# Two post-norm layers on one core: the second layer's block 0 prepared inside the experts' last units, with shifts per four heads

**Profiler page.** One profiled execution on the slowest core, in us unless ns is written; L12 is line 12 of the kernel. 1 busy time (PEld: TensorE's weight loads), 2 busy tenths in 40 slices (PEclk: granted clock), 3 DMA queues, 4 the chain that ended last, 5 costly groups with the idle time before them and its releaser, 6 DMA issues.

```text
span 1328.5 us, 16280 instructions
## 1 busy us (share of the span) xinstructions
PE 1156.7 (87%) x5872; PEld 751.2 (57%) x5872; DVE 820.2 (62%) x1674; ACT 477.0 (36%) x866; POOL 178.1 (13%) x121
## 2 busy tenths in 40 slices
PE   4588988989757899999999999567999999899996
PEld 1243333435336688888888888533344443378885
DVE  3556667564865756666666656536778888544444
ACT  0015543535422322222222222111666667743221
POOL 5412132210112001110101100140001010010000
PEclk9669988979658999999999999776899999999999
DMA  6624150321011232223132221075053634000000
GB/s 225 97 54 76 39 91 18 74 41 37 1 40 58 78 115 92 64 92 99 63 101 91 64 62 51 0 137 102 33 101 72 103 73 119 2 0 17 16 1 32
DMA packets 51601, 87.35 MB, mean 66 GB/s; under 512 B 11169, under 2 KB 20929, under 8 KB 50113
## 3 DMA queue, kind: packets, MB, share of 16 engines
q1 hardware_dynamic: 51520, 86.32, 26.5%
HBM read 68.57 MB, written 17.72 MB: 65 GB/s over the span
## 4 chain that ended last, share of the span: by engine, by line
PE 70%; DVE 18%; issue 3%; ACT 3%; POOL 3%; DMA 2%; SPq 0%; DVEq 0%; POOLq 0%; ACTq 0%
PE bank L1277 23%; PE bank L1286 13%; PE bank L1224 7%; PE bank L1239 7%; PE bank L1164 6%; DVE mx L966 4%; PE bank L1205 3%; PE bank L1268 2%; PE bank L1189 2%; DVE stats L766 2%; ACT probs L675 1%; PE bank L1249 1%; DVE x_nat L775 1%; PE bank L1111 1%; DVE h_lo L1043 1%
## 5 line engine op out<-in xcount | busy, mean ns | idle before, releaser
L966 DVE TENSOR_REDUCE mx<-bank 128x1 f32<-128x307 f32 (+1 forms) x512 | 269.2, 574 | 80.2 <-PE bank L1205 79.3
L675 ACT ACTIVATE probs<-bank 128x512 f32<-128x512 f32 (+1 forms) x448 | 243.6, 593 | 164.2 <-PE bank L1224 163.5
L1205 PE MATMUL bank<-ks,qs 48*128 48x308 f32 (+1 forms) x512 | 200.3, 471 | 44.7 <-DVE mx L966 34.1
L1224 PE MATMUL bank<-qs,ks 64*128 64x512 f32 (+1 forms) x448 | 172.1, 487 | 19.4 <-ACT probs L675 16.0
L1224 PEld LDWEIGHTS bank<-qs,ks 64*128 64x128 f32 (+1 forms) x448 | 70.3, 186 | 184.4 <-ACT probs L675 128.5
L716 ACT ACTIVATE silu<-bank 128x512 f32<-128x512 f32 x96 | 57.4, 598 | 282.7 <-PE bank L1277 282.7
L1277 PE MATMUL bank<-x_th,m_hi 128*128 128x512 f32 x384 | 153.0, 398 | 6.6 <-DVE prod L1031 6.6
L1277 PE MATMUL bank<-x_th,m_lo 128*128 128x512 f32 x384 | 151.8, 395 | 0.0
L1277 PE MATMUL bank<-x_tl,m_hi 128*128 128x512 f32 x384 | 150.6, 392 | 0.0
L1031 DVE TENSOR_TENSOR prod<-bank,silu 128x512 f32<-128x512 f32 x96 | 66.2, 690 | 123.2 <-PE bank L1277 123.2
L1205 PEld LDWEIGHTS bank<-ks,qs 48*128 48x128 f32 x512 | 91.8, 208 | 84.4 <-DVE mx L966 63.2
(11 more groups left out here) (166 smaller groups left out, 1675.5 us busy)
## 6 DMA issues: line engine op xcount, KB each, us to landing
qs<-park SPq DMA_DIRECT2D x96, 128.0 KB, 4.3
c_wide<-park_c SPq DMA_DIRECT2D x64, 192.0 KB, 2.8
m_raw<-in_moe SPq DMA_DIRECT2D x8, 1152.0 KB, 6.4
c_wide<-park_c SPq DMA_DIRECT2D x64, 128.0 KB, 2.9
park<-st_hi SPq DMA_DIRECT2D x24, 256.0 KB, 2.0
park<-st_lo SPq DMA_DIRECT2D x24, 256.0 KB, 2.3
ks<-park SPq DMA_DIRECT2D x48, 128.0 KB, 7.6
c_wide<-park_c SPq DMA_DIRECT2D x64, 64.0 KB, 2.7
```

What stands on the lines that cost most here:

```text
L675: nc.scalar.activation(probs[0:n, s % P_RING, :], score_b[s % SCORE_N][0:n, :], ACT.Exp, scale=HD ** -0.5).then_inc(L.exp_done, 1)
L966: V.reduce_max(mx[:, par, qt, h:h + 1], max_b[n % MAX_N][:, first:], AX).then_inc(L.max_done, 1)
L1205: mm(max_b[n % MAX_N][:, first:], qs[b % 2][rows, h // 2, qt * P:(qt + 1) * P], ks[b % 2][rows, h // 2, first:], start=True, stop=True).th ...
L1224: mm(score_b[s % SCORE_N][0:n, :], ks[b % 2][rows, h // 2, at:at + n], qs[b % 2][rows, h // 2, :], start=True, stop=True).then_inc(L.score ...
```

**Old kernel.**

| what | value |
|---|---|
| time, median of 3 runs | 1338.05 us |
| profiled execution: its time, its span | 1330.84 us, 1328.5 us |
| busy: PE, DVE, ACT, POOL | 1156.7, 820.2, 477.0, 178.1 us |
| chain that ended last, by engine | PE 70%, DVE 18%, issue 3%, ACT 3%, POOL 3%, DMA 2% |
| granted TensorE clock, mean | 0.91 |

**Task.**

```python
x = _layernorm(x + _L0_attn_ref(x, ...))      # rotary, keys limited to 307 of 512
x = _layernorm(x + _L0_ffn_ref(x, ...))       # 32 experts, top 8 of them weighted
x = _layernorm(x + _L1_attn_ref(x, ...))
x = _layernorm(x + _L1_ffn_ref(x, ...))       # gate, up, silu, down

def _L1_attn_ref(x, wq, bq, wk, bk, wv, bv, wo, bo):
    q = (x @ wq.T + bq)...; k = (x @ wk.T + bk)...; v = (x @ wv.T + bv)...
    scores = jnp.einsum('bhqd,bhkd->bhqk', q, k) / jnp.sqrt(jnp.asarray(Hd, x.dtype))
    weights = jax.nn.softmax(scores, axis=-1)
    out = jnp.einsum('bhqk,bhkd->bhqd', weights, v)
    return out.transpose(0, 2, 1, 3).reshape(B, S, D) @ wo.T + bo
```

**Change tried.** Block 0's part of the second layer's plan (transposes, chunks, stacks, six maxima) is carried out within expert units 84 to 96, on banks of its own, and the order of the last expert units is altered so that block 0 is through with the experts earlier. The lead is 28 maxima in place of 44, block 1's first two chunks stand in the rounds of block 0, and a shift covers four heads instead of eight, so that a block has four of them. Block 3's normalisation behind the experts stands after round 0 of the second layer's attention. Buffers change places so that the two stages do not overlap: the two layers use opposite stack buffers, and the memory fills are cut and moved.

```diff
 MOE_ORDER = [...] + \
-    [(n, blk) for n in range(2, GROUPS) for blk in range(B)]
+    [(n, blk) for n in range(2, GROUPS - 2) for blk in range(B)] + \
+    [(GROUPS - 2, 0), (GROUPS - 2, 1), (GROUPS - 1, 0), (GROUPS - 2, 2), (GROUPS - 2, 3)] + \
+    [(GROUPS - 1, blk) for blk in range(1, B)]
+EARLY_USES, EARLY_MAX = 6, 6
+EARLY = {84: [("xt", 0, 0), ("xt", 0, 1)], 85: [("chunk", 0, 0)], 86: [("chunk", 0, 1)], 87: [("chunk", 0, 2)], 88: [("chunk", 0, 3)]}
+EARLY_FIRST = {94: [("max", 0, 0)], 95: [("max", 0, 2)], 96: [("max", 0, 4)]}
+EARLY_SECOND = {94: [("max", 0, 1)], 95: [("max", 0, 3)], 96: [("max", 0, 5)]}
+EARLY_MOVES = {90: [("chunk", 0, 0)], 91: [("chunk", 0, 1)], 92: [("stack", 0, 0), ("chunk", 0, 2)], 93: [("chunk", 0, 3)],
+               95: [("stack", 0, 1)]}
...
-    lead = 48 if rope else 44
+    lead = 48 if rope else 28
...
-        plan += [("xt", 0, 0), ("xt", 0, 1)] + chunks(0, 0, 1) + [("stack", 0, 0)]
-        plan += chunks(0, 2, 3) + [("stack", 0, 1), ("value", 0, 0), ("value", 0, 1), ("xt", 1, 0), ("xt", 1, 1)]
-        plan += maxima(0, 12) + chunks(1, 0) + maxima(12, 20) + chunks(1, 1) + [("stack", 1, 0)] + maxima(20, 32) + [("shift", 0, 0)] + maxima(32, lead)
+        plan += [("xt", 0, 0), ("xt", 0, 1)] + chunks(0, 0, 1, 2, 3) + [("stack", 0, 0), ("stack", 0, 1)]
+        plan += maxima(0, 16) + [("shift", 0, 0), ("value", 0, 0)] + maxima(16, 20) + [("value", 0, 1)]
+        plan += maxima(20, 24) + [("xt", 1, 0), ("xt", 1, 1)] + maxima(24, lead)
         slots = [
-            lambda b: ([], [], [], []),
-            lambda b: ([], [], [], [("heads", b - 1, 3)]),
+            lambda b: ([], [], [], [("chunk", b + 1, 0)]),
+            lambda b: ([], [("shift", b, 1)], [], [("heads", b - 1, 3)]),
+            lambda b: ([], [], [], [("chunk", b + 1, 1), ("stack", b + 1, 0)]),
             lambda b: ([], [], [], [("out", b - 1, 0)]),
             lambda b: ([], [], [], [("proj", b - 1, 0)]),
+            lambda b: ([], [("shift", b, 2)], [], [("heads", b, 0)]),
             lambda b: ([], [], [], [("proj", b - 1, 1)]),
-            lambda b: ([], [], [("norm", b - 1, 0)], [("heads", b, 0)]),
-            lambda b: ([], [("shift", b, 1)], [("norm", b - 1, 1)], [("chunk", b + 1, 2)]),
-            lambda b: ([], [], [], [("chunk", b + 1, 3), ("stack", b + 1, 1)]),
-            lambda b: ([], [], [], [("xt", b + 2, 0), ("xt", b + 2, 1)]),
-            lambda b: ([], [], [], [("heads", b, 1)]),
+            lambda b: ([], [], [], [("chunk", b + 1, 2)]),
+            lambda b: ([], [], [("norm", b - 1, 0)], [("chunk", b + 1, 3), ("stack", b + 1, 1)]),
+            lambda b: ([], [("shift", b, 3)], [("norm", b - 1, 1)], [("heads", b, 1)]),
             lambda b: ([], [], [], [("value", b + 1, 0)]),
             lambda b: ([], [], [], [("value", b + 1, 1)]),
-            lambda b: ([], [], [], [("chunk", b + 2, 0)]),
+            lambda b: ([], [], [], [("xt", b + 2, 0), ("xt", b + 2, 1)]),
             lambda b: ([], [("shift", b + 1, 0)], [], [("heads", b, 2)]),
-            lambda b: ([], [], [], [("chunk", b + 2, 1), ("stack", b + 2, 0)]),
+            lambda b: ([], [], [], []),
             lambda b: ([], [], [], []),
         ]
...
 # SyncE
                     if kind == "shift":
                         sp.wait_ge(*read(L, L.use[kind, b, j]))
-                        sp.dma_start(park_m[b % 2, j], nm_t[j][:].bitcast(f32)).then_inc(L.shift_parked, 16)
-                        sp.wait_ge(L.shift_parked, 16 * (2 * b + j + 1))
-                        sp.dma_start(qs[b % 2][48:113:64, 4 * j:4 * j + 4, :].bitcast(f32), ...).then_inc(L.shifted[j], 16)
+                        sp.dma_start(park_m[b % 2, hs], nm_t[j % 2][0:L.heads, :].bitcast(f32)).then_inc(L.shift_parked, 16)
+                        sp.wait_ge(L.shift_parked, 16 * (L.shifts * b + j + 1))
+                        sp.dma_start(qs[par(L, b)][48:113:64, pairs, :].bitcast(f32), ...).then_inc(L.shifted[j], 16)
...
 # TensorE, at the end of unit u and behind the experts
+                if u in EARLY:
+                    pe.wait_ge(ld_w1, 64)
+                    attention(L1, EARLY[u])
-            pe.wait_ge(ln_done, 2 * B)
-            pe.wait_ge(ld_w1, 64)
-            attention(L1)
+            pe.wait_ge(moe.silu_done, units)
+            pe.wait_ge(moe.prod_done, units)
+            pe.wait_ge(moe.acc_read, GROUPS * B)
+            attention(L1, L1.rest)
...
 # VectorE, behind the experts
-            dve.wait_ge(ln_done, 2 * B)
-            dve.wait_ge(ld_w1, 64)
-            attention(L1)
+            attention(L1, L1.rest[:L1.lead_end])
+            norm_stats(2 * B - 1, x_nat[:, NT * (B - 1):NT * B, :])
+            norm_apply(2 * B - 1, x_nat[:, NT * (B - 1):NT * B, :])
+            attention(L1, L1.rest[L1.lead_end:])
```

More of the change, by code:

```diff
@@ L123, in attention_plan @@
             lambda b: ([], [], [], []),
         ]
-        ahead = {r: [("convert", r - 6, 0)] for r in range(6, 6 + F_CH)}
+        ahead = {r: [("convert", r - 8, 0)] for r in range(8, 8 + F_CH)}
         ahead[0] = [("fetch", 0, 0)]
@@ L254, in build @@
         x_th = place("x_th", [P, KD, B * T], f32r)
+        top[0] = qk_at + 2 * stack_size
         x_tl = place("x_tl", [P, KD, B * T], f32r)
+        assert top[0] <= qk_at + 3 * stack_size
         m_raw0 = place("m_raw0", [P, G_COLS], f32)
         c_t = [place(f"c_t{i}", [E_N, T], f32) for i in range(3)]
-        assert top[0] <= qk_at + 2 * stack_size
-        top[0] = qk_at + 2 * stack_size
+        assert top[0] <= qk_at + 4 * stack_size
+        top[0] = qk_at
         m_hi0 = place("m_hi0", [P, G_COLS], f32r)
         m_lo0 = place("m_lo0", [P, G_COLS], f32r)
-        c_wide = [place(f"c_wide{i}", [P, T], f32) for i in range(CSLOTS)]
-        assert top[0] <= qk_at + 4 * stack_size
+        assert top[0] <= qk_at + 2 * stack_size
+        c_wide = [place(f"c_wide{i}", [P, T], f32, at=roped_at + 4 * T * i) for i in range(CSLOTS)]
         top[0] = qk_at + 4 * stack_size
@@ L288, in build @@
         h_lo = [place(f"h_lo{i}", [P, T], f32r) for i in range(HSLOTS)]
+        assert top[0] <= mx_at
         top[0] = region
@@ L327, in layer @@
             L.n, L.rope, L.per_quad, L.rounds = n, r, per_quad, 4 * per_quad
+            L.shifts = 2 if r else 4
+            L.heads = H // L.shifts
             L.plan = attention_plan(per_quad, r)
+            L.early_uses, L.early_max = (0, 0) if r else (EARLY_USES, EARLY_MAX)
+            L.rest = L.plan if r else L.plan[EARLY_USES + 2 + EARLY_MAX:]
+            L.lead_end = next(i for i, step in enumerate(L.rest) if step == ("score", 0, 4))
             L.use = misc_uses(L.plan)
@@ L352, in layer @@
             L.shift_parked = sem(f"l{n}_shift_parked")
-            L.shifted = [sem(f"l{n}_shifted{i}") for i in range(2)]
+            L.shifted = [sem(f"l{n}_shifted{i}") for i in range(L.shifts)]
             if r:
@@ L366, in build, with par, misc_bank, max_bank @@
         STACK_N = 12
-        STACK_SET, V_SET = [2, 5], [3, 6]
+        L0.stack_set, L0.v_set = [[2, 2], [5, 5]], [3, 6]
+        L1.stack_set, L1.v_set = [[2, 4], [7, 7]], [5, 8]
+        def par(L, b):
+            return (b + 1 - L.n) % 2
+        def misc_bank(L, u):
+            return side_b if u < L.early_uses else misc_b[u % 2]
+        def max_bank(L, n):
+            return bank[4] if n < L.early_max else max_b[n % MAX_N]
         def read(L, u):
@@ L464, in widen, with attention @@
                                  park_c[blk, GROUP * n + e].partition_broadcast(hi - lo)).then_inc(moe.wide[u % CSLOTS], 16)
-            def attention(L):
-                for kind, b, j in L.plan:
+            def attention(L, plan):
+                for kind, b, j in plan:
                     if kind == "fetch":
@@ L497, in attention @@
                                     first = L.col_at[0] if which else 0
-                                    sp.dma_start(stacks[b % 2][at:at + HD, 4 * j:4 * j + 4, first:].bitcast(f32),
+                                    sp.dma_start(stacks[par(L, b)][at:at + HD, 4 * j:4 * j + 4, first:].bitcast(f32),
                                                  heads[odd][:, :, first:]).then_inc(L.stacked[j], 16)
@@ L515, in _ @@
                 widen(u)
+                attention(L1, EARLY_MOVES.get(u, []))
                 if u == MOE_PARK:
@@ L550, in fill @@
                 for i in range(2):
-                    fills += [(qs[i][:].bitcast(f32), 0.0), (ks[i][:].bitcast(f32), 1.0), (v_aug[i][:], 1.0)]
+                    at = par(L, i)
+                    cuts = [(0, 4), (4, 8)] if L.n and i == 0 else [(0, 8)]
+                    for lo, hi in cuts:
+                        fills += [(qs[at][:, lo:hi].bitcast(f32), 0.0), (ks[at][:, lo:hi].bitcast(f32), 1.0)]
+                    fills += [(v_aug[i][:], 1.0)]
                 for i in range(first, end):
@@ L568, in attention @@
                                                 ALU.subtract).then_inc(L.split_done, 1)
```

(89 more changed lines are left out.)

60 lines of the change are left out of this document (33 added, 27 removed).

**Predicted.** It took a chain, not an engine, to bound the kernel: 73 us from the last expert addition to the first shift's landing. Gross 50, net about 24 us gained, 24 lost to late shifts: 1332 us, 1306 to 1356 in 8 of 10.

**Effect.** Run time went up by 0.86%.

| | before | after |
|---|---|---|
| time, median of 20 runs each | 1330.41 us (1325.3 to 1346.19) | 1341.62 us (1336.16 to 1349.04) |
| ratio after to before | | 1.0086, interval 1.0068 to 1.0105 |
| span of the profiled execution | 1328.5 us | 1344.0 us |
| granted TensorE clock, mean | 0.91 | 0.906 |
| last expert addition to first score of the second layer | 73.4 us (854.48 to 927.87) | 21.2 us (872.17 to 893.38) |

The kernel is 11 us slower.

What follows compares the result with a forecast made beforehand.

Steps and rivals of the forecast that it cites:

- The gain in the lead: From the experts' end to the second layer's first score: 20 to 24 us estimated, less than a third of the 73.
- The work pushed into the expert units: Block 0's transposes, chunks and stack, moved into expert units 84 to 95, cost the experts about 13 us.
- The work pushed into the rounds: Second layer's rounds take over sixteen maxima, block 1's first chunks and eight further shifts: about 11 us.
- the displaced normalisation: Block 3's normalisation, moved behind round 0, holds VectorE for some 3 us of waits.
- The late shift: Heads 12 to 15, issued in round 9 behind a stack, needed in round 12: TensorE stands still 8 us in three blocks, 24 us.
- may see a lower clock after each: TensorE's clock may fall after each standstill for the shift of heads 12 to 15; no separate size given.
- the slower rival: Each late shift costs 14 us with clock loss, round 5's shift another 5, less saved in lead: 1368 us; slower 0.12.
- net gain of 24 us: Shorter lead, gross 50 us, less the costs in experts, rounds and normalisation waits: net about 24 us.
- gain and loss nearly cancel: Net gain of about 24 us against 24 us of standstill for late shifts; within 2% has chance 0.64.
- the order on one queue: In the rounds, the DMA queue's order takes the gain back: the shift lands some 19 us after the chunk, against three 3.5 us rounds.

**Why the prediction was wrong.**

The forecast was no change beyond 2%, at 1332 us, a little under the 1338.05 us then known for the kernel before. The kernel takes 1341.62 us, within the range given, but it is slower than the kernel before (1330.41 us over 20 runs, ratio 1.0086), and that is the wrong side.

The main cause of the outcome is the place of one step in the plan. The shift of heads 12 to 15 (it transposes the row maxima of these heads, parks them in HBM and writes them back into the stack), needed three rounds later, was issued directly behind the twelve transfers that bring back half of the next block's Q and K (its second stack). TensorE stood still 7.47, 5.81 and 5.88 us for it in blocks 0 to 2, and ran at half clock behind these waits. With that stack moved behind the shift, and nothing else altered, the kernel took 1315.7 us, 25.9 us less than the changed kernel and 14 less than the kernel before.

- **The gain in the lead**, the stretch from the last expert addition to the first score, was forecast as 20 to 24 us in place of 73. It is 21.2 us. Right.
- **The work pushed into the expert units** was priced at 13 us. The experts take 13.4 us longer, 461.8 us for 448.4, and all of it falls behind unit 83: from the weighted product of unit 1 to that of unit 83 it is 361.7 us for 361.9. Right.
- **The work pushed into the rounds** (sixteen maxima, two chunks, eight more shifts) and the displaced normalisation were priced at 11 and 3 us. With the waits taken away the rounds last 251.5 us instead of 236.7: 14.8 us. Right as a sum. With the normalisation put back and the fills held until it was done, the lead grew by 3.8 us and the rounds of blocks 0 to 2 shrank by 3.9, so its place is worth nothing either way.
- **The late shift** was named as what takes the gain back, with 8 us of standstill for each of three blocks, 24 us. By the medians it is 25.9 us. That the size came out is partly luck: its waits are 19.2 us, less than forecast, and what the sum left without a price made up for it, 3.2 us of the smaller waits for the shift of heads 8 to 11 and 6.7 us of lower clock behind the waits of blocks 0 to 2 (29.1 us in all in the traces). That TensorE "may see a lower clock after each" was said, but only the slower rival counted it.
- **The step that failed** is the net gain of 24 us that was to stand against this loss ("gain and loss nearly cancel"). Two kernels in which the late shift no longer waits behind the stack are 14 us faster than the kernel before, not 24: 1315.7 us with the stack moved and 1316.43 us with the late shifts on GpSimd's queue, for 1330.06 us in the same series of runs. A gain of 14 and a loss of 26 make the kernel 11 us slower. The priced parts of the gain did come out in the traces (52.2 less 13.4 less 14.8 us is 24.0), so the missing 10 us lie outside of the parts that the sum priced. One such term, put at nothing, is the first layer: the memory fills moved there hold up VectorE (two operations of 0.42 us take 3.67 and 2.10), its first score starts at 97.0 instead of 93.2 us, and the experts begin 4.3 us later. Where the other 6 us lie stays open. One execution of each kernel was traced, and the start of the experts differs by 15 us among the five kernels with the change.
- **The start of the sum** was also off: 24 us won and 24 lost is no change from whatever the kernel before takes, and that was 1330 rather than 1338. No term of the sum leads from 1338 to the 1332 that was stated.

A wait that ends does not end its cost. From 958 to 964 us, behind the wait of 7.47 us, TensorE's granted clock is 0.51, near the lower of its two levels (1.2 GHz), and each score takes 0.79 us instead of 0.50. In blocks 0 to 2 TensorE is busy for 190.8 us in the changed kernel and for 183.6 with the stack moved, for the same 1013 products. The longest stretch at the lower clock is another matter: it lies at the end of block 3, 23 us at 0.50 from 1152 us on, behind 9 us (1145 to 1154) in which TensorE was busy for 6.5 and waited 1.39 us for VectorE, and no shift is waited for there. It made block 3's rounds 62.0 us long. They took 55.9 with the stack moved (the clock was at 0.50 from 1133 to 1135 us), and 55.9 as well with the normalisation put back and the fills held, where TensorE still waited 8.02, 7.12 and 7.26 us for the late shift. So these 6 us are not shown to be the late shift's; why the clock fell for so long in the one kernel and not in the others stays open.

The mechanism needs one correction. The forecast put the delay down to the order on one queue. With the late shifts issued on GpSimd's queue the kernel took 1316.43 us, but the writes that started right behind a stack's issues took 8.51, 7.87 and 7.25 us there too; those that started ahead of a stack landed in 1.83 to 1.96 us. It is the stack's traffic that holds the small write up, whichever of the two queues it is on, and the queue's order decides which of the two starts first.

**What to carry to other kernels.**

When a step that others wait for is cut into smaller and more frequent ones, put each on the timeline against the bulk transfers around it: a transfer of 8 KB that lands in 1.4 to 2.3 us by itself took 6.7 to 9.1 us behind 1.5 MB, and GpSimd's queue in place of SyncE's didn't change that, an earlier start did. Price a standstill of TensorE together with the half clock behind it; here that added about 2 us to each wait of 6 to 7 us. When memory fills are moved, look at what VectorE does beside them in the new place. And a change that loses is worth taking apart by stage before it is dropped: here one step, moved by one round, turned 0.9% slower into 1.3% faster.

**What the runs showed of the hardware.**

GpSimd's fills stopped VectorE: four normalising operations of 128x256 in float32 took 10.95 us beside four memory fills that ran one after another from 890.82 to 901.70 us, and 1.38 us without them; the single operation went from 408 ns (median) to 3674 ns, about the length of one fill. In the changed kernel itself two clipping operations of the first layer went from 0.42 us to 3.67 and 2.10 beside fills of 3.51 and 1.96 us. The Trainium skill, page "SBUF — State Buffer", section "Who interferes with whom", says that VectorE's operations of this kind can enter a mode that uses the port pair shared with GpSimd, and that the one that comes second is then blocked for the whole instruction of the other. The trace agrees: the slowest operation lasted 3674 ns beside fills of 3.54 us. VectorE's row maxima, in the changed kernel, ran at 0.61 us each beside the same fills (ten in 6.07 us from 874.22 on), unhindered.
